# A count matrix built on TensorE in pieces of 512 columns in place of 256

### What does this kernel compute?

```python
x = x + _L0_gnn_ref(_layernorm(x), edge_index_t, W, b)     # agg = segment_sum(m[dst], src) + m, scaled by deg ** -0.5
x = x + _L0_ffn_ref(_layernorm(x)[None], ...)[0]           # attention over slices
x = x + _L1_gnn_ref(_layernorm(x), edge_index, ...)        # two rounds of mean aggregation: segment_sum(x[src], dst)
x = x + _L1_ffn_ref(_layernorm(x)[None], ...)[0]           # eight experts
# src: uniform over the nodes; dst: 6250 * uniform ** 2, so low destinations have many edges, high ones few
```

### Which lines change?

A piece of the matrix is now 128 sources by 512 destinations, which fills one PSUM bank, in place of 128 by 256, half a bank. A block of sources has 13 pieces in place of 26. A piece's last step is seldom full, so fewer pieces make fewer steps: 2208 (138 batches of 16) in place of 2848 (178). The mask `wide` has 512 columns; so that its indices stay exact in bf16, ramp and index run from -256 to 255. The address of a bank is reached through a view of PSUM as bytes. The wait on cleared banks comes every 4 steps in place of 8, so a batch has 6 words in place of 5. ScalarE's moves and clears are the same in number and size. The key's fields are one bit wider or narrower; the sort has the same steps.

```diff
--- before.py
+++ after.py
@@ -43,17 +43,18 @@
 COLS = 2048
 BLKS = COLS // P
 assert LANES * HELD == E and HELD % 64 == 0 and HELD <= COLS
-TILES = NSLAB + NSLAB % 2
-UNITS = TILES // 2
-AHEAD = 4
-MOVES = UNITS // 2 + 1
-PAIRS = NB * UNITS
-HIGH = 1 << 15
+WIDE = 2 * SW
+TILES = -(-NSLAB // 2)
+AHEAD = 3
+MOVES = TILES // 2 + 1
+PIECES = NB * TILES
+HIGH = 1 << 14
+LOW = 16
 MODULI = (16, 17, 19, 21)
 PERIOD = 16 * 17 * 19 * 21
 UNIT_OF = [PERIOD // m * pow(PERIOD // m, -1, m) for m in MODULI]
 PACK = 1 << 10
-NOWHERE = NB * TILES
+NOWHERE = PIECES
 FRONT = ((LANES // 2) * (COLS - HELD) + 2 * COLS) // P
 CHUNKS = -(-E // P)
 assert FRONT * P == (LANES // 2) * (COLS - HELD) + 2 * COLS
@@ -181,7 +182,7 @@
 
 
     nc = k.nc
-    lost = struct.unpack("f", struct.pack("I", (HIGH + NOWHERE) << 15))[0]
+    lost = struct.unpack("f", struct.pack("I", (HIGH + NOWHERE) << LOW))[0]
     with ExitStack() as c:
         node = k.sb(c, "node", [LANES, 2, HELD], i32)
         low = k.sb(c, "low", [LANES, HELD], i32)
@@ -305,13 +306,13 @@
                 dve.wait_ge(edges_in, 32)
                 src, dst = node[:, 0, :], node[:, 1, :]
                 step(ts(bucket[:, 0, :], src, 7, None, ALU.logical_shift_right))
-                step(ts(bucket[:, 1, :], dst, 8, None, ALU.logical_shift_right))
+                step(ts(bucket[:, 1, :], dst, 9, None, ALU.logical_shift_right))
                 step(ts(bucket[:, 0, :], bucket[:, 0, :], float(TILES), float(HIGH), ALU.mult, ALU.add))
                 step(tt(bucket[:, 0, :], bucket[:, 0, :], bucket[:, 1, :], ALU.add))
-                step(ts(bucket[:, 0, :], bucket[:, 0, :], 15, None, ALU.logical_shift_left))
-                step(ts(low[:, :], src, P - 1, 8, ALU.bitwise_and, ALU.logical_shift_left))
+                step(ts(bucket[:, 0, :], bucket[:, 0, :], LOW, None, ALU.logical_shift_left))
+                step(ts(low[:, :], src, P - 1, 9, ALU.bitwise_and, ALU.logical_shift_left))
                 step(tt(bucket[:, 0, :], bucket[:, 0, :], low[:, :], ALU.bitwise_or))
-                step(ts(low[:, :], dst, SW - 1, None, ALU.bitwise_and))
+                step(ts(low[:, :], dst, WIDE - 1, None, ALU.bitwise_and))
                 step(tt(bucket[:, 0, :], bucket[:, 0, :], low[:, :], ALU.bitwise_or))
                 step(ts(key[0:LANES, 0, 0:HELD], bucket[:, 0, :].bitcast(fp32), sign[0:LANES, 0:1], None, ALU.mult))
 
@@ -497,14 +498,14 @@
     with ExitStack() as c:
         ones = k.sb(c, "ones", [P, P], bf16)
         irow = k.sb(c, "irow", [P, SPAN], fp32)
-        orow = k.sb(c, "orow", [P, PAIRS], fp32)
+        orow = k.sb(c, "orow", [P, PIECES], fp32)
         icol = k.sb(c, "icol", [P, NG], fp32)
         base = k.sb(c, "base", [P, BLKS], fp32)
         top = k.sb(c, "top", [P, BLKS], i32)
         beta = k.sb(c, "beta", [P, BLKS], fp32)
         after = k.sb(c, "after", [P, BLKS], fp32)
         mask = k.sb(c, "mask", [P, 2, SPAN], bf16)
-        omask = k.sb(c, "omask", [P, 2, PAIRS], bf16)
+        omask = k.sb(c, "omask", [P, 2, PIECES], bf16)
         crow = k.sb(c, "crow", [1, SPAN], fp32)
         idx = k.sb(c, "idx", [P, NG], i32)
         bcol = k.sb(c, "bcol", [P, NG], fp32)
@@ -513,7 +514,7 @@
         whole = k.sb(c, "whole", [1, BATCHES * BATCH // 4], i32)
         pair = k.sb(c, "pair", [1, BATCHES, 2], i32)
         both = k.sb(c, "both", [1, NB, 8], i32)
-        erow = k.sb(c, "erow", [1, PAIRS], i32)
+        erow = k.sb(c, "erow", [1, PIECES], i32)
         got = k.sb(c, "got", [P, NG, P], fp32)
         identb = k.sb(c, "identb", [P, P], bf16)
         work = k.sb(c, "work", [P, 2, 8 * P], i32)
@@ -534,7 +535,7 @@
                               allow_small_or_imprecise_dtypes=True)
                     pool.memset(ones[:, :], 1.0)
                     pool.iota(irow[:, :], [[1, SPAN]], base=0, channel_multiplier=0, allow_small_or_imprecise_dtypes=True)
-                    pool.iota(orow[:, :], [[2, PAIRS]], base=1, channel_multiplier=0, allow_small_or_imprecise_dtypes=True)
+                    pool.iota(orow[:, :], [[1, PIECES]], base=0, channel_multiplier=0, allow_small_or_imprecise_dtypes=True)
                     pool.iota(icol[:, :], [[P, NG]], base=HIGH, channel_multiplier=1, allow_small_or_imprecise_dtypes=True)
                     step(pool.memset(identb[:, :], 0.0))
                     step(pool.affine_select(out=identb[:, :], in_=identb[:, :], compare_op=ALU.not_equal, fill=1.0,
@@ -552,7 +553,7 @@
                     step = Own(dve, own)
                     tt, ts, stt = nc.vector.tensor_tensor, nc.vector.tensor_scalar, nc.vector.scalar_tensor_tensor
                     lasts = key[:, 0, :].bitcast(i32).rearrange("p (t n) -> p t n", n=P)[:, :, P - 1]
-                    step(ts(top[:, :], lasts, 15, None, ALU.logical_shift_right))
+                    step(ts(top[:, :], lasts, LOW, None, ALU.logical_shift_right))
                     step(nc.vector.tensor_copy(beta[:, :], top[:, :]))
                     dve.wait_ge(consts, 1)
                     step(tt(after[:, :], beta[:, :], base[:, :], ALU.add))
@@ -573,21 +574,20 @@
                     step(stt(bcol[:, :], at, -1.0, icol[:, :], ALU.mult, ALU.add))
 
                     rows = brow[:, 0:BATCHES * BATCH]
-                    step(ts(place[:, :], rows, 15, None, ALU.bitwise_and))
+                    step(ts(place[:, :], rows, 7, None, ALU.bitwise_and))
                     each = place[:, :].rearrange("p (n j) -> p n j", j=4)
                     step(ts(whole[:, :], each[:, :, 0], float(UNIT_OF[0]), None, ALU.mult))
                     for j in range(1, 4):
                         step(stt(whole[:, :], each[:, :, j], float(UNIT_OF[j]), whole[:, :], ALU.mult, ALU.add))
                     step(nc.vector.tensor_copy(k.slots[:, :, 0:4], whole[:, :].rearrange("p (n j) -> p n j", j=4)))
-                    firsts = rows.rearrange("p (n h s) -> p n h s", h=2, s=BATCH // 2)[:, :, :, 0]
-                    step(ts(pair[:, :, :], firsts, 1, None, ALU.logical_shift_right))
-                    step(stt(pair[:, :, 0], pair[:, :, 1], float(PACK), pair[:, :, 0], ALU.mult, ALU.add))
-                    step(ts(k.slots[:, :, 4], pair[:, :, 0], float((AHEAD + 1) * (PACK + 1)), None, ALU.add))
-
-                    passed = pE[0:1, :, :].rearrange("p a n -> p (a n)")[:, 0:PAIRS]
+                    firsts = rows.rearrange("p (n h a s) -> p n h a s", h=2, a=2, s=BATCH // 4)[:, :, :, :, 0]
+                    step(stt(pair[:, :, :], firsts[:, :, :, 1], float(PACK), firsts[:, :, :, 0], ALU.mult, ALU.add))
+                    step(ts(k.slots[:, :, 4:6], pair[:, :, :], float((AHEAD + 1) * (PACK + 1)), None, ALU.add))
+
+                    passed = pE[0:1, :, :].rearrange("p a n -> p (a n)")[:, 0:PIECES]
                     step(tt(erow[:, :], orow[0:1, :], passed, ALU.add))
                     step(ts(erow[:, :], erow[:, :], 4.0, None, ALU.add))
-                    by_line = erow[:, :].rearrange("p (b u) -> p b u", u=UNITS)
+                    by_line = erow[:, :].rearrange("p (b u) -> p b u", u=TILES)
                     step(ts(both[:, 0::2, 0:6], by_line[:, 0::2, 1:12:2], 2, None, ALU.logical_shift_right))
                     step(ts(both[:, 0::2, 6:7], by_line[:, 0::2, 12:13], 2, None, ALU.logical_shift_right))
                     step(ts(both[:, 1::2, 0:7], by_line[:, 1::2, 0:13:2], 2, None, ALU.logical_shift_right))
@@ -599,7 +599,7 @@
                     pe.wait_ge(consts, 1)
                     for t in range(BLKS):
                         pe.wait_ge(masks_made, 2 * t + 2)
-                        for v, o, n in ((mask, pC, SPAN), (omask, pE, PAIRS)):
+                        for v, o, n in ((mask, pC, SPAN), (omask, pE, PIECES)):
                             for i in range(-(-n // 512)):
                                 lo, hi = i * 512, min(n, i * 512 + 512)
                                 last = nc.tensor.matmul(o[:, i, 0:hi - lo], ones[:, :], v[:, t % 2, lo:hi],
@@ -624,13 +624,13 @@
                         n = hi - lo
                         bits = got[:, lo:hi, :].bitcast(i32).rearrange("p g n -> p (g n)")
                         a, b, eq = work[:, 0, 0:n * P], work[:, 1, 0:n * P], same[:, 0:n * P]
-                        step(ts(a, bits, 15, None, ALU.logical_shift_right))
-                        step(ts(b, bits, 8, P - 1, ALU.logical_shift_right, ALU.bitwise_and))
+                        step(ts(a, bits, LOW, None, ALU.logical_shift_right))
+                        step(ts(b, bits, 9, P - 1, ALU.logical_shift_right, ALU.bitwise_and))
                         step(tt(eq.rearrange("p (g n) -> p g n", n=P), a.rearrange("p (g n) -> p g n", n=P),
                                 bcol[:, lo:hi].unsqueeze(2).to_broadcast([P, n, P]), ALU.is_equal))
-                        step(ts(a, bits, SW - 1, None, ALU.bitwise_and))
+                        step(ts(a, bits, WIDE - 1, None, ALU.bitwise_and))
```

(32 more changed lines are left out.)

### What did one profiled run look like?

How to read it: one execution, slowest core, us unless ns; L and a number is a source line. 1 busy time by engine, 2 the same in 40 slices (tenths; PEclk the granted TensorE clock), 3 DMA queues, 4 the chain that set the end, 5 groups by cost and what they waited for, 6 DMA issues and landing times. The chain is left out here.

```text
span 4883.7 us, 58666 instructions
## 1 busy us (share of the span) xinstructions
PE 3736.3 (77%) x18234; PEld 2700.8 (55%) x18238; DVE 2489.1 (51%) x3345; ACT 1372.0 (28%) x2559; POOL 539.5 (11%) x540
## 2 busy tenths in 40 slices
PE   5821256666666799999798889999789999529991
PEld 3511123333333466666565658888558888528881
DVE  6699656666666444444486547777411111323442
ACT  3300057667677322222132310000110000123341
POOL 2200200000000000000021230000210000141114
PEclk9955666666666899999898999999899999559996
DMA  2000044444444677777400347777667777132215
GB/s 68 0 0 0 21 180 175 171 168 170 173 174 175 201 232 232 232 232 232 128 0 0 100 182 304 298 303 295 215 228 308 311 313 310 65 111 95 78 44 166
DMA packets 451606, 817.01 MB, mean 167 GB/s; under 512 B 17513, under 2 KB 419907, under 8 KB 437408
## 3 DMA queue, kind: packets, MB, share of 16 engines
q1 hardware_dynamic: 431488, 754.36, 43.3%
q0 software_dynamic: 20000, 61.23, 3.5%
HBM read 585.81 MB, written 229.72 MB: 167 GB/s over the span
## 5 line engine op out<-in xcount | busy, mean ns | idle before, releaser
L783 PE MATMUL acc<-wide,hot 128*128 128x256 bf16 x2848 | 606.1, 378 | 354.1 <-ACT acc L762 154.1
L999 PE MATMUL cS<-m_parts,turned 128*128 128x512 f32 x2401 | 707.4, 416 | 0.7
L783 PEld LDWEIGHTS acc<-wide,hot 128*128 128x128 bf16 x2848 | 336.1, 118 | 624.2 <-issue 452.2
L1762 PE MATMUL f1A<-u_parts,f_piece 128*128 128x512 f32 x2401 | 555.8, 392 | 22.4 <-DMA f_piece<-counts 22.4
L1762 PE MATMUL f2A<-u_parts,f_piece 128*128 128x512 f32 x2401 | 550.6, 392 | 25.6 <-DMA f_piece<-counts 25.6
L1762 PEld LDWEIGHTS f2A<-u_parts,f_piece 128*128 128x128 f32 x2401 | 453.2, 189 | 123.5 <-DMA f_piece<-counts 29.2
L1762 PEld LDWEIGHTS f1A<-u_parts,f_piece 128*128 128x128 f32 x2401 | 451.6, 189 | 117.4 <-DMA f_piece<-counts 23.3
L999 PEld LDWEIGHTS cS<-m_parts,turned 128*128 128x128 f32 x2401 | 408.5, 190 | 56.2 <-DVE turned L939 4.3
L939 DVE CAST turned<-cT 128x512 fp32r<-128x512 bf16 x294 | 202.5, 689 | 427.1 <-PE cT L986 425.8
L727 DVE TENSOR_TENSOR wide<-ramp,twice 128x4096 bf16<-128x4096 bf16 x178 | 406.7, 2285 | 0.0
L727 DVE TENSOR_TENSOR hot<-ramp,twice 128x2048 bf16<-128x2048 bf16 x178 | 218.1, 1226 | 345.4 <-PE acc L783 336.3
(11 more groups left out here) (359 smaller groups left out, 4488.1 us busy)
## 6 DMA issues: line engine op xcount, KB each, us to landing
f_piece<-counts SPq DMA_DIRECT2D x50, 3200.0 KB, 10.6
rows<-counts SPq DMA_DIRECT2D x49, 3200.0 KB, 12.4
f_piece<-counts SPq DMA_DIRECT2D x50, 3072.0 KB, 10.3
counts<-line SPq DMA_DIRECT2D x270, 512.0 KB, 2.9
h_raw<-in_L_ffn_w SPq DMA_DIRECT2D x16, 1024.0 KB, 7.2
rest<-p_res POOLq DMA_DIRECT2D x14, 896.0 KB, 4.7
f_old<-rest SPq DMA_DIRECT2D x48, 256.0 KB, 10.6
counts<-line SPq DMA_DIRECT2D x24, 384.0 KB, 2.5
```

Of the source, the lines that this page charges most:

```text
L783: last = nc.tensor.matmul(places[:, bass.ds(slot, 1), :].rearrange("p a n -> p (a n)"), hot[:, par, s, :], wide[:, par, s, :], start=False ...
L999: last = nc.tensor.matmul(pS[par][:, :, :].rearrange("p a d -> p (a d)"), tile[:, n, :], m_parts[:, b, :, :].rearrange("p a d -> p (a d)") ...
L1762: last = nc.tensor.matmul(pA[par][j][:, :, :].rearrange("p a d -> p (a d)"), tile[:, b - lo_b, j * P:(j + 1) * P], u_parts[:, b, :, :].rea ...
```

### How fast was the old version?

| | |
|---|---|
| time, median of 3 runs | 4891.48 us (4891.33 to 4891.7) |
| time of the profiled execution | 4885.19 us |
| its span, mean granted clock | 4883.7 us, 0.84 |
| PE, PEld busy | 3736.3 us (77%), 2700.8 us (55%) |
| DVE, ACT, POOL busy | 2489.1 us (51%), 1372.0 us (28%), 539.5 us (11%) |
| tally's matmuls (L783): number, busy, idle before them | 2848, 606.1 us, 354.1 us |
| tally's moves (L759) and clears (L762) on ACT | 343 each, 318.9 us and 317.3 us busy |
| stage_tally | from about 632 us to 1586 us of the span |

### What was predicted before the run?

The prediction took TensorE's burst plus its gap to bound the tally stage. From 4891 us it took 69 us there and 14 us where steps are laid out, giving 4808 us; it predicted 4810 us, range 4735 to 4915 us.

### Faster or slower?

Change in run time: -2.4%.

The changed kernel takes 4770.18 us (4767.02 to 4773.62) against 4891.59 us for the kernel before on the same chip: ratio 0.9755, 95% interval 0.9743 to 0.9766, or 121 us less.

What follows compares the result with a forecast made beforehand.

Steps and rivals of the forecast that it cites:

- What bounds the stage before: Tally stage before the change: a batch costs about 5.36 us, set by TensorE's burst plus its gap.
- VectorE's masks: Tally stage: both masks take 5.65 us a batch; 138 batches need 780 us, the floor of the stage.
- TensorE's clock: Tally stage: the mean granted clock rises from 0.66 to about 0.75 with longer bursts, an estimate.
- The batch, the mis-sized term: Tally stage: 4.6 us + 1.8 us, about 6.4 us a batch; 885 us against 954, 69 us less.
- The burst: TensorE's 16 steps of 512 columns in the tally stage: 4.6 us at a mean clock of about 0.75.
- The 6.8 us put down for a burst at the low clock: Tally stage: 16 steps of 512 columns take about 6.8 us at 1.2 GHz, twice the slow burst's streaming.
- The gap: TensorE's stand between batches in the tally stage: 1.8 us a batch in the sum, partly hidden at the low clock.
- The stage that lays out the steps: Ahead of the tally stage: 18 groups of 128 in place of 23, 14 us less, mostly in line.
- The path to slower: Tally stage: clock stays mostly at 0.50, gap isn't hidden; 1007 us, ending at 4930 us; slower given 0.17.

### Why was the prediction right in direction and range, and too small?

The kernel became 121 us faster because TensorE's own work set the tally stage, and the change makes that work shorter: 640 steps and 40 batch starts fewer. In the profiled executions the tally stage lost 108 us (845.5 in place of 953.7), the stage that lays out the steps about 16 us, and the stages behind took 8 us more. That VectorE's second mask and ScalarE's clears were not the limit is shown: with the mask halved and the clears cut to 128 columns at once the kernel before still took 4899.9 us against 4887.7 us, and VectorE and ScalarE waited 529 and 484 us for TensorE. That fewer steps and starts account for the gain is worked out from the trace, not undone by a run of its own.

A few words are used below. A start is the distance from a batch's last step to the next batch's first; waits inside are the distances of 0.5 us and more between steps of one batch; spacing is the sum of all others. Before, they came to 406, 44 and 499 us of the 949 us from first to last step; after, to 281, 110 and 448 us of 839 us.

- **What bounds the stage before: right.** The prediction named TensorE's burst (its 16 steps) plus the gap until the next batch starts. A start cost 2.30 us. Most of it is the load of the batch's words into registers (median 1.66 us); with one load of ten words for two batches the starts without a load took 0.80 us each, those with one 3.82 us, and the kernel was 26 us slower. Long loads go with the stores of counts: 0.99 us on average with no data packet in flight, 1.89 us with some. Whether the stores cause it stays open, since no run left them out.
- **VectorE's masks: the cost right, the floor not reached.** 5.65 us a batch was forecast and 5.64 us measured, 778 us in all. The prediction called this the floor of the stage, and the stage stayed 67 us above it. The masks alone don't set it: with the destination mask halved, the changed kernel gained 8 us, within the noise of that comparison.
- **TensorE's clock: the right sign, too little.** 0.75 was estimated, 0.91 was granted in the stage after, against 0.66 before. With the products cut back to 256 columns the changed kernel had 0.64 with as many steps, so the longer products raised it. Of the distances between the starts of two products, about 1570 lie between 0.21 and 0.23 us after the change and about 225 between 0.42 and 0.44 us (some 48 more there only span a product that has no record), the two clocks at 512 columns; before, with 256 columns, some 1660 lay at 0.21 to 0.22 us. A step of 512 columns at the high clock thus streams as long as one of 256 did at the low clock. The Trainium skill, page "TensorE: Matmul & The Clock Gate", section "Wait — 56ns, not 53.3ns?", gives 215.7 ns and 426.7 ns for 512 columns at the two clocks; the trace agrees.
- **The batch, the mis-sized term.** The prediction had a burst of 4.6 us and a gap of 1.8 us, 6.4 us a batch and 885 us in all (138 x 6.4 is 883). Measured were 845 / 138 = 6.12 us and 845 us: 108 us less than before in place of 69. The burst was put too long: a step took 0.226 us where it didn't wait, 3.6 us for 16, and the clock is most of that. The 6.8 us put down for a burst at the low clock fits the distances of 0.42 to 0.44 us, although twice the 3.59 us named as its source is 7.2 us. The gap was right: a start of 2.05 us, less the last step's own 0.23 us, is 1.8 us. What had no term in the sum is the waits for cleared banks inside batches, 110 / 138 = 0.8 us. The two errors, 1.0 us too much and 0.8 us too little, nearly cancel, so it is partly luck that the batch came out so close.
- **The stage that lays out the steps: right.** 14 us less was forecast; the tally stage began 16.5 us earlier.
- **The path to slower** (1007 us for the stage at the low clock) didn't come about: the clock rose.

Why the gain isn't 40 batches at their old price, 40 x 5.36 = 214 us: at the old prices the stage would have 2070 distances within batches x 0.189 us = 391 us, 137 starts x 2.30 us = 315 us and 44 us of waits inside, 750 us in place of 949. It took 839 us. 57 us went to products of 512 columns (448 - 391), 66 us to waits inside batches, and 34 us came back in shorter starts (281 against 315), at least in part since words are more often loaded while a burst still runs: 119 steps begin during 57 of the 138 loads, against 35 during 35 of 178 before. The width is on the path: with products cut back to 256 columns the changed kernel took 4730.8 us, 39 us less than the change by its ratio.

What sets the stage after the change is shared. Halving VectorE's destination mask gave 8 us, cutting ScalarE's clears 31 us, both together 57 us; in the trace the steps' span fell by 17, 24 and 48 us, so it isn't shown that the two together give more than their sum. With both cut, starts and spacing still fill 749 of 791 us, so TensorE's own work remains the largest part. ScalarE's clears now hold it up within batches: waits inside fell from 110 to 36 us with short clears, while starts rose from 281 to 317 us and fell to 299 us once the mask was halved too. How these split at each point stays open.

The finer wait for cleared banks, which is part of the change, isn't a source of gain by itself: put alone into the kernel before, it made that 32 us slower (4920.1 against 4888.4 us). The waits inside batches vanished (44 us), the starts rose by as much, and the spacing rose by 33 us; a sixth word and two more waits a batch are the likely cause. In the changed kernel it was not taken out, because with pieces of a whole bank a wait every eight steps could ask for banks that are cleared only behind those steps.

### What carries over to other kernels?

When an engine works in short bursts with register work between them, count its instructions and its starts before its arithmetic; fewer, larger steps paid here even though each did more work, and the granted clock, 0.91 with products of 512 columns and 0.64 with products of 256, gave part of that work back. A busy share of 92%, as VectorE's here, doesn't make an engine the limit, and a wait booked to an engine doesn't either: cut that engine's work, alone and together with its nearest rival, and see whether the time moves. Price the fixed cost of a step by the distance between the starts of its instructions, not by the page's busy time. Then list the waits that the change can create as well as those it removes: here they were the term that the sum lacked.

### What did the runs show of the hardware that was not expected?

- A load of words into TensorE's registers took at least 0.58 us for five words, 0.82 us for six and 1.07 us for ten, with medians of 1.66, 1.48 and 2.41 us (the six in the changed kernel): merging two loads into one saved nothing, and the kernel became 26 us slower.
- Freeing the other engines didn't shorten TensorE's starts: with ScalarE's clears cut in the kernel before they rose from 406 to 429 us while the waits inside batches fell from 44 to 19 us, and the total stayed.
- The granted clock of the stage followed the length of the products at the same number of steps: 0.91 with 512 columns, 0.64 with 256.
